# One square and one reduction in place of four squares with sums, and three VectorE stages in another order

### Which function is being tuned?

```python
xn = layernorm(x)                                   # x: (8, 256, 256)
# attention
q, k, v = silu(causal_conv4(xn @ W_qkv.T))          # 16 key heads, 32 value heads of 128
q, k = l2norm(repeat(q, 2)), l2norm(repeat(k, 2))
beta, decay = sigmoid(xn @ W_b.T), exp(-exp(A_log) * softplus(xn @ W_a.T + dt_bias))
def step(state, inp):                               # scan over 256 tokens
    state = state * d_t
    delta = (v_t - k_t @ state) * b_t
    state = state + outer(k_t, delta)
    return state, q_t @ state
o = scan(step)
y = o * silu(xn @ W_z.T)
y = y * rsqrt(mean(y * y, axis=-1) + 1e-6) * norm_w
s = y @ W_out.T
# experts: top 2 of softmax(gelu(xn @ rw1) @ rw2)
for e in range(8):
    Ye = gelu(xn @ w1[e] + b1[e]) @ w2[e] + b2[e]
    Ce = gelu(b1[e]) @ w2[e] + b2[e]
    out += active[e] * weight[k] * where(idx[k] == e, Ye, Ce)
return x + s * silu(out)
```

### Which lines change?

There are four parts. ScalarE's four `Square` activations with `accum_out` become one `Square` over all 512 columns, and VectorE sums them with one `tensor_reduce` in a new stage `y_sums` ahead of `y_norm`. The level-0 mask of the second chunk, and that of the first, move right behind `matrix_A` in VectorE's list. `decays` (the scan) moves behind the second chunk's level-4 mask. The level-0 masks signal a semaphore of their own, `s_n0`, in place of `s_nP`, whose counts shift by one a head; the tail's gates and bias share one pair of semaphores in place of two.

```diff
@@ def y_square(x)
-                spare(act, s_yss, x.j)
-                for n in range(4):
-                    ins = a.activation(ysq[:, n, :], y[x.q][:, n // 2, n % 2, :], ACT.Square, accum_out=ysum[:, n:n + 1])
-                ins.then_inc(s_ysq, 1)
+                spare(act, s_ysm, x.j)
+                a.activation(ysq[:], y[x.q][:].rearrange("p c v t -> p (c v) t"), ACT.Square).then_inc(s_ysq, 1)
@@ def tail_bias(x)
-                    act.wait_ge(s_tB, 1)
-                    a.copy(biasr, tail_b[:, 0:H]).then_inc(s_tcb, 1)
+                    act.wait_ge(s_tT, 2)
+                    a.copy(biasr, tail_b[:, 0:H]).then_inc(s_tc, 1)
@@ def matrix_A(x)
                 if x.j:
-                    dve.wait_ge(s_nP[0], (x.j - 1) * NLEV + 1)
-                    dve.wait_ge(s_nP[1], (x.j - 1) * NLEV + 1)
+                    dve.wait_ge(s_n0, 2 * x.j)
@@ def mask(x, k, ch)
-                v.tensor_tensor(new, src, mk.unsqueeze(1).to_broadcast(wide), ALU.mult).then_inc(s_nP[ch], 1)
+                v.tensor_tensor(new, src, mk.unsqueeze(1).to_broadcast(wide), ALU.mult) \
+                    .then_inc(s_nP[ch] if k else s_n0, 1)
@@
+            def y_sums(x):
+
+                ready(dve, s_ysq, x.j)
+                spare(dve, s_yss, x.j)
+                v.tensor_reduce(ysum[:], ysq[:], AX_X, ALU.add).then_inc(s_ysm, 1)
+
             def y_norm(x):
 
-                ready(dve, s_ysq, x.j)
+                ready(dve, s_ysm, x.j)
@@ def step(at_lag), VectorE
                 at_lag(1, conv, 1, 0)
+                at_lag(3, mask, 4, 1)
                 at_lag(2, decays)
-                at_lag(3, mask, 4, 1)
                 at_lag(2, expert_add)
...
                 at_lag(2, matrix_A)
+                at_lag(2, mask, 0, 0)
+                at_lag(2, mask, 0, 1)
                 at_lag(4, full_output_1)
-                at_lag(2, mask, 0, 0)
                 at_lag(2, matrix_M)
                 at_lag(5, add)
                 at_lag(3, mask, 6, 1)
-                at_lag(2, mask, 0, 1)
                 at_lag(1, own_gates)
...
                 at_lag(1, norms_floor)
+                at_lag(4, y_sums)
                 at_lag(0, conv, 0, 2)
                 at_lag(4, y_norm)
@@ def level_X(x, k, ch), TensorE
-                ready(pe, s_nP[ch], x.j * NLEV + k)
-                if k == 0:
+                if k:
+                    ready(pe, s_nP[ch], x.j * (NLEV - 1) + k - 1)
+                else:
+                    ready(pe, s_n0, 2 * x.j + ch)
                     spare(pe, s_X[ch], x.j * NLEV)
```

More of the change, by code:

```diff
@@ L517, in main_phase @@
         s_yss = sem("y_ss_ready")
+        s_ysm = sem("y_sq_summed")
         s_yl = sem("yT_lo_ready")
@@ L551, in main_phase @@
         s_facc = sem("expert_out_added")
-        s_tT = sem("gates_transposed")
-        s_tc = sem("gates_copied")
+        s_tT = sem("gates_bias_transposed")
+        s_n0 = sem("neg_P_level0_ready")
+        s_tc = sem("gates_bias_copied")
         s_tj = sem("bias_only_joined")
-        s_tB = sem("bias_transposed")
-        s_tcb = sem("bias_copied")
         s_to = sem("tail_in_psum")
@@ L596, in main_phase @@
             "other_T": (s_ol,), "other_h": (s_ohc,), "other_l": (s_oc,), "own_h": (s_whc,), "own_l": (s_wc,), "counts": (s_act,),
-            "experts": (s_facc,), "tail_gates": (s_tc,), "tail_bias": (s_tcb,), "tail_out": (s_ffn,)}
+            "experts": (s_facc,), "tail_gates": (s_tc,), "tail_bias": (s_tc,), "tail_out": (s_ffn,)}
         items = {"other_T": (0, NO), "other_h": (0, NO), "other_l": (0, NO), "own_h": (0, 1), "own_l": (0, 1), "counts": (NO - 1, NO),
@@ L655, in take_level @@
                 if 0 <= x.j - back < NJ:
-                    ready(nc.tensor, s_nP[other], (x.j - back) * NLEV + level)
+                    ready(nc.tensor, s_nP[other], (x.j - back) * (NLEV - 1) + level - 1)
                     return
@@ L1684, in tail_bias @@
                         last = nc.tensor.transpose(tail_b[:, h * P:(h + 1) * P], biasT[:, h, :], ident[:])
-                    last.then_inc(s_tB, 1)
+                    last.then_inc(s_tT, 1)
             def tail_out(x):
@@ L1690, in tail_out @@
                     take(x, "tail_out")
-                    pe.wait_ge(s_tc, 1)
-                    pe.wait_ge(s_tcb, 1)
+                    pe.wait_ge(s_tc, 2)
                     pe.wait_ge(S["s_c3"], 32)
```

### Where does the old version spend its time?

One profiled execution on the slowest core, in us unless ns is written; L12 is line 12 of the kernel. 1 busy time (PEld: TensorE's weight loads), 2 busy tenths in 40 slices (PEclk: granted clock), 3 DMA queues, 4 the chain that ended last, 5 costly groups with the idle time before them and its releaser, 6 DMA issues.

```text
span 423.8 us, 11956 instructions; the slowest of 8 cores (418.0 to 423.8 us)
## 1 busy us (share of the span) xinstructions
PE 373.3 (88%) x4170; PEld 320.2 (76%) x4170; DVE 351.2 (83%) x932; ACT 338.9 (80%) x867; POOL 309.5 (73%) x336
## 2 busy tenths in 40 slices
PE   2628789798999999999999999999999999897764
PEld 1426577587888888898888888888888788785652
DVE  3697788698999999998989898989899899876433
ACT  1895657588989898989898989898989998966451
POOL 3846896667999799988998998889888855424210
PEclk9956969699999999999999999999999999999885
DMA  8649998646397766958595858484849100000000
GB/s 186 224 106 215 274 234 216 168 136 146 56 200 163 174 165 162 178 136 178 142 196 133 181 149 189 128 185 140 198 134 204 27 2 4 2 0 2 2 0 26
DMA packets 16426, 56.79 MB, mean 134 GB/s; under 512 B 1864, under 2 KB 6256, under 8 KB 12400
## 3 DMA queue, kind: packets, MB, share of 16 engines
q1 hardware_dynamic: 10288, 40.82, 33.3%
q0 software_dynamic: 6080, 15.21, 22.5%
HBM read 70.93 MB, written 0.29 MB: 168 GB/s over the span
## 4 chain that ended last, share of the span: by engine, by line
PE 60%; issue 13%; ACT 8%; DVE 8%; DMA 7%; POOL 3%; SPq 1%; ACTq 0%; POOLq 0%; DVEq 0%
PE b_shared L1552 8%; PE b_shared L1590 6%; PE b_shared L1576 6%; PE b_X L1759 5%; DMA decay_rows<-decay_scratch 5%; PE b_shared L1848 4%; PE b_shared L1564 4%; PE b_shared L1811 3%; DVE conv L1125 3%; PE b_P L1747 2%; PE b_shared L1732 2%; DMA weights_raw<-in_wattn 2%; PE b_s L1793 2%; PE b_shared L1705 2%; PE b_s L1827 1%
## 5 line engine op out<-in xcount | busy, mean ns | idle before, releaser
L1125 DVE SCALAR_TENSOR_TENSOR conv<-b_shared,conv_w,conv 128x255 f32<-128x255 f32 (+2 forms) x192 | 82.9, 473 | 9.4 <-ACT conv L867 8.9
L75 POOL TENSOR_TENSOR expert_lo<-weights_raw,expert_hi 128x512 f16<-128x512 f32 x64 | 73.9, 1158 | 0.3
L918 ACT CAST X_XT<-b_X 128x256 f16<-128x256 f32 x160 | 60.3, 384 | 7.6 <-PE b_X L1759 6.8
L75 POOL TENSOR_TENSOR front_w_lo<-weights_raw,front_w_hi 128x512 f16<-128x512 f32 x48 | 60.1, 1270 | 7.3 <-ACT front_w_hi L81 7.0
L1204 DVE TENSOR_TENSOR neg_P<-b_P,level_masks 128x128 f16<-128x128 f32 x160 | 45.2, 283 | 16.3 <-PE b_P L1747 15.7
L1747 PE MATMUL b_P<-X_XT,A_hi 128*128 128x64 f16 x384 | 43.8, 196 | 4.2 <-ACT X_XT L918 2.5
L1759 PE MATMUL b_X<-neg_P,X_XT 128*128 128x64 f16 x320 | 39.1, 195 | 2.1 <-DVE neg_P L1204 1.7
L782 POOL TENSOR_TENSOR E_strict_beta<-E_incl_beta,identity_beta 128x512 f32<-128x512 f32 x16 | 20.3, 1267 | 26.6 <-DVE E_incl_beta L1159 26.6
L1759 PE MATMUL b_X<-X_XT,neg_P 128*128 128x64 f16 x320 | 38.9, 193 | 0.0
L1747 PEld LDWEIGHTS b_P<-X_XT,A_hi 128*128 128x128 f16 x384 | 30.4, 103 | 10.2 <-issue 4.0
L1590 PE MATMUL b_shared<-expert_hi,hidden_hi 128*128 128x256 f16 x128 | 34.9, 272 | 0.0
(11 more groups left out here) (280 smaller groups left out, 1409.7 us busy)
## 6 DMA issues: line engine op xcount, KB each, us to landing
weights_raw<-in_wexp SPq DMA_DIRECT2D x16, 1024.0 KB, 8.8
weights_raw<-in_wattn SPq DMA_DIRECT2D x15, 1024.0 KB, 7.0
expert_hi<-in_wexp POOLq DMA_DIRECT2D x15, 512.0 KB, 10.1
front_w_hi<-in_wattn POOLq DMA_DIRECT2D x14, 384.0 KB, 10.7
decay_rows<-decay_scratch SPq DMA_DIRECT2D x16, 256.0 KB, 11.3
x_other<-in_x SPq DMA_DIRECT2D x7, 256.0 KB, 11.6
out_w_hi<-in_wattn POOLq DMA_DIRECT2D x7, 256.0 KB, 12.5
weights_raw<-in_wattn SPq DMA_DIRECT2D x1, 768.0 KB, 8.8
```

Of the source, the lines that this page charges most:

```text
L75: return g.tensor_tensor(lo, raw, hi, ALU.subtract)
L918: a.copy(grown(XX[x.q], ch, k), grown(b_X, ch, k)).then_inc(s_X[ch], 1)
L1125: ins = v.scalar_tensor_tensor(cv[:, m, old:], src, tap_weight(S, x.j, m, tap), cv[:, m, old:], ALU.mult, ALU.add)
```

### How long did it take before?

| what | value |
|---|---|
| time of the kernel before, 3 runs | 425.49, 440.57, 440.93 us (median 440.57) |
| profiled execution, its own time | 425.73 us |
| span of its slowest core, core 1 | 423.8 us (cores 418.0 to 423.8) |
| TensorE busy | 373.3 us, 88% of the span |
| VectorE busy | 351.2 us, 83% |
| ScalarE busy | 338.9 us, 80% |
| GpSimd busy | 309.5 us, 73% |
| chain that ended last | TensorE 60%, issue 13%, ScalarE 8%, VectorE 8%, DMA 7%, GpSimd 3% |

### Faster or slower?

The edit cost 1.2% of the run time.

| kernel | runs, us | median | ratio to the kernel before |
|---|---|---|---|
| before | 425.49, 428.36, 440.57, 440.93 | 434.47 | |
| changed | 432.37, 432.60, 432.77, 451.11 | 432.69 | 1.0119, 95% interval 1.0068 to 1.0170 |

The two runs of about 441 us and the one of 451 us are disturbed ones, which the ratio leaves out; that is why it says slower where the medians seem to say the reverse. The change cost about 1.2%, some 5 us.

A forecast was written before the change was run, and what follows sets the result against it. TensorE was taken to set the pace in the middle, busy for 20.92 of 21.02 us a step. The sum was 425.5 - 0.7 at the end + 0 in the middle = 424.8 us, range 421 to 441.

The forecast's parts named there:

- The step that failed: Middle steps, level-0 masks: moving them may give VectorE some tenths back or cost TensorE nothing; 0 in the sum.
- The scan: VectorE, moved behind a mask of 0.3 us: GpSimd's work on the 1.3 us scan starts 0.3 us later, off the path.
- The reduction: VectorE, each step: one 128x512 reduction of about 0.66 us still fits, 18.99 becoming about 19.65 of 21.02 us.
- The strongest way to slower: VectorE's in-order queue: 0.66 us reduction holds each of 16 steps, giving 436 us; slower by over 2% had chance 0.05.
- The end: Last head's squares on ScalarE, ahead of the closing products: 1.28 becomes 0.6 us, up to 0.7 us back; norm about level.

### Why was the prediction wrong?

**The main cause.** The kernel became 1.2% slower (432.4 to 432.8 us against 425.5 and 428.4), where 424.8 us and no loss were forecast, because the two level-0 masks were put ahead of matrix M and of the add into the output sum in VectorE's fixed order. Those two read banks of PSUM that TensorE takes over next. TensorE is busy for 20.92 us of a step of 21.02, so it has next to nothing with which to make up for a wait. With the masks alone moved the kernel took 435.1 us, a ratio of 1.016 (1.009 to 1.024); with only the square and the reduction 1.003 (0.9995 to 1.007); with only the scan moved 0.999 (0.996 to 1.001). And with no mask moved, but an idle copy put ahead of M, it took 1.008 (1.005 to 1.011); about two thirds of that at most are the longer steady steps. The two kernels that stayed within 0.3% have the new semaphores too, so those are not the cost. How late the add ends sets the length of a step, kernel by kernel (means over six steps in the middle and the shorter of the two kinds of step, median core):

| kernel | add's end behind A's start, us | step, us |
|---|---|---|
| scan moved alone | 2.65 | 21.00 |
| square and reduction alone | 2.67 | 21.04 |
| before | 2.68 | 21.04 |
| first mask alone right behind A | 2.77 | 21.06 |
| idle copy ahead of M | 2.86 | 21.19 |
| the change | 2.95 | 21.26 |
| both masks alone | 2.99 | 21.25 |
| the change, second chunk's output ahead of the masks | 3.29 | 21.61 |

From 2.68 to 3.29 the add is 0.61 us later and the step 0.57 us longer: all but the first few hundredths arrive in full. This is shown for the steady steps, where the clock was 1.00 throughout; the whole time holds the first two steps and the gaps told below as well.

**The step that failed.** The prediction said that moving the masks might give VectorE some tenths back "or cost TensorE nothing either way", and put 0 into the sum for the middle. It looked at how long each engine is busy and asked whether the new work fits in; it did not ask which operations the moved ones were put ahead of, and who waits for those. The trace of before had the answer. M ended 0.44 us before TensorE's bias-only products, which take the bank that M reads, but the add ended only 0.12 us before the transposes of q and k, which take the bank that it reads, and a start 0.05 us behind the signal is the least that any of the kernels shows. So there were 0.07 us to spare, and two masks and the wait of the first for A made the add 0.27 us later. The part left over, 0.2 us, came back as 0.22 us a step. The stated range, 421 to 441 us, does hold 432.7, but by luck: its upper end allowed for the scatter of the kernel before, and the working gave this change no cost.

**The same step in the lead-in cost 1.6 us at once.** VectorE and TensorE in the first step, before and then changed, core 6 of each:

```profile
52.78 0.59 DVE L1204 TENSOR_TENSOR neg_P<-A,level_masks 128x128 f16<-128x128 f32 x1
53.28 0.74 DVE L1182 TENSOR_TENSOR M<-b_shared,E_incl_beta 128x256 f32<-128x256 f32 x2
53.94 1.20 DVE L1204 TENSOR_TENSOR neg_P<-A,level_masks 128x128 f16<-128x128 f32 x1
```

```profile
54.12 0.16 PE L1602 MATMUL b_shared<-gelu_b_hi_lo,expert_hi 128*128 128x2 f16 x1
```

```profile
52.74 2.36 DVE L1201 TENSOR_TENSOR neg_P<-A,level_masks 128x128 f16<-128x128 f32 x2
55.01 0.74 DVE L1179 TENSOR_TENSOR M<-b_shared,E_incl_beta 128x256 f32<-128x256 f32 x2
```

```profile
55.85 0.16 PE L1607 MATMUL b_shared<-gelu_b_hi_lo,expert_hi 128*128 128x2 f16 x1 [1.44 <-issue]
```

Here the masks ran beside GpSimd's weight splits and took 2.36 us instead of 0.51. M ended at 55.75 instead of 54.02, and TensorE's products started 0.10 us behind it in both kernels. The first step took 23.81 us instead of 22.17 on the median core. The clock isn't the reason: where the granted clock of the step was 0.85 or 0.86 in both traces, it took 22.1 to 22.2 and 23.65 to 23.85 us. Core 6 itself had 0.92 before and 0.79 after, and so 21.93 and 24.34 us. Where GpSimd's operation happened to stand otherwise, the loss moved too: on two cores of the kernel before the first mask took 1.85 and 1.38 us and the step 23.57 and 22.97, and on two cores with the masks alone moved the second took 0.29 us and the step 22.07.

**The scan.** "GpSimd's work on it starts 0.3 us later, off the path" was half right: as a whole the move cost nothing (0.999), but it is on the path in every second step. There the scan ran into a weight split of GpSimd, took 1.82 us, and the residual that follows it held TensorE. From the changed kernel's core 1, VectorE, GpSimd and TensorE:

```profile
250.71 1.82 DVE L1157 TENSOR_TENSOR_SCAN E_incl_beta<-decay_rows,identity_beta 128x512 f32<-128x512 f32 x1
```

```profile
249.16 2.28 POOL L75 TENSOR_TENSOR front_w_lo<-weights_raw,front_w_hi 128x512 f16<-128x512 f32 x2
```

```profile
253.69 0.28 PE L1805 MATMUL b_s<-D_hi,identity 128*128 128x256 f16 x1 [0.29 <-DVE residual L1207]
```

Those steps are 0.38 us longer in the changed kernel, and 0.42 us longer (21.42 against 21.00) with the scan alone moved; with the masks alone moved the wait for the residual is not there. With the scan alone moved the loss is given back in the second step, 22.08 us instead of 25.82, since a level-0 mask there took 0.31 us instead of 1.76, a wait of TensorE of 0.88 us fell away, and its granted clock stayed at 1.00 on four cores and at 0.93 on three, where it had been 0.87 on five and 0.93 on three. In the changed kernel it is not given back: the two masks took 2.04 us on core 1, TensorE waited 0.73 us ahead of its bias-only products, the clock was 0.87, and the step took 25.75 us.

**The reduction: right.** It was to fit into VectorE's slack, and it did: steps of 21.04 us with it alone (ratio 1.003, 0.9995 to 1.007). It stands where VectorE had waited 0.57 us for the convolution's first tap. The strongest way to slower that the prediction named, this reduction pacing each step, was the wrong rival.

**The end: mis-sized.** "1.28 becomes 0.6 us, so up to 0.7 us comes back." From the start of the last squares to the start of the last high half of y it was 5.04 us before (410.39 to 415.43) and 5.18 after (416.78 to 421.96); nothing came back on the slowest cores. Over all eight it was 5.04 us on every core before, and 4.72 to 5.17 on seven and 6.64 on the eighth after, so at most 0.3 us of the 0.7 did. The closing products did start earlier, but the norm took over: in the changed kernel the reduction waits behind the add into the output sum, and from the squares' start to the norm it is 1.53 us instead of 1.31. The transposes behind the norm then took 1.08 us on this core, where they took 0.63 before: the granted clock had fallen to 0.5 just ahead of them, and before it did so only as they ended. The norm's part:

```profile
416.78 0.63 ACT L965 ACTIVATE y_sq<-y 128x512 f32<-128x512 f32 x1 [1.67 <-issue]
```

```profile
417.00 0.69 DVE L1262 TENSOR_TENSOR attn_sum<-attn_sum,b_shared 128x512 f32<-128x512 f32 x1 [1.10 <-PE b_shared L1854]
417.60 0.68 DVE L1242 TENSOR_REDUCE y_sq_sum<-y_sq 128x4 f32<-128x512 f32 x1
418.31 0.17 DVE L1248 TENSOR_SCALAR y_mean_sq_eps<-y_sq_sum 128x4 f32<-128x4 f32 x1
```

**What stays open.** With the first mask alone moved the steady steps stayed at 21.06 us and the kernel still took 1.0097 (1.006 to 1.013). Its trace shows two gaps in place of a steady loss: TensorE idle for 0.9 to 2.0 us ahead of one matmul in the sixth step on five of eight cores, with a late packet of its instruction queue just before, and in the seventh a scan of 2.05 to 2.18 us beside GpSimd, once. The kernel with the idle copy ahead of M has both, and the one with the square and reduction alone has the first. So this list of VectorE cost 1% by ways that the steady steps don't show, and whether the place right behind A causes the late packet no run isolated. How the 5 us divide between the lead-in and the middle over many runs isn't known either; the split of 1.6 us in the first step and the rest later is that of one trace, which has no such gap in its sixth step.

### What carries over to other kernels?

Where one engine is full, ask of every operation that is moved which others it now stands ahead of, and how long before its reader each of those ends. That spare time, here 0.07 us out of a step of 21, is the room for the move; the busy share of the moving engine (19 of 21 us) says nothing on it. And look at signals that free a buffer as well as at those that hand over data: the two waits of the steady loss were of the first kind, and nothing of what the moved masks compute was in them. Last, where one cause is put to the test by single edits, read the steady steps and the whole time apart: here the first followed the cause to 0.05 us, while the whole carried gaps of 1 to 2 us that came and went with the kernel.

### What did the runs show of the hardware?

Two VectorE operations of this kernel with both inputs in SBUF, the level-0 mask and the scan, did not run beside a GpSimd operation on SBUF that had started first; each waited for its end. The second level-0 mask took 1.04 us before, beside a weight split, and 0.51 us for two where GpSimd was idle; masks of the same shape from PSUM stayed at 283 to 285 ns. The scan took 1.21 us alone and 1.82 us where a GpSimd operation had 0.73 us still to run (until 251.44). By the Trainium skill, SBUF — State Buffer, section "SBUF: two separate sides", VectorE and GpSimd share one pair of ports as an exclusive lock, which a VectorE operation with two inputs in SBUF takes against a GpSimd operation that reads SBUF: whichever starts first keeps it for its whole instruction and the other fully blocks. The trace agrees for the scan and the masks where GpSimd was first, by these numbers. An operation with one input in SBUF was not held: the reduction over 512 columns took 671 to 686 ns in all its 16 places on core 1.

TensorE's granted clock fell to 0.5 in the second step of the kernel before, during the second of two idle times, of 1.20 and 0.88 us, and stayed there for 6.8 us on core 1; with the second of them gone it stayed at 1.00 on four cores of eight and fell on the other four. The step took 25.84 us on core 1 before and 21.35 us where the clock stayed. So a wait of 0.88 us in the lead-in went with a loss of 4.5 us.

That made the result hard to foresee from durations. The same two masks cost 0.51, 1.05 or 2.36 us by what GpSimd did beside them, and the place where they took 0.51 us, with GpSimd idle, was one that made TensorE wait.
